# Two grouped attentions: rotations moved to GpSimd, half the shifts to VectorE from PSUM, key norms as scales, maxima spread without diagonals, longer lags and a new task table

### What is the reference?

```python
def _L1_xattn_ref(x, context, Wq, Wk, Wv, Wo, q_norm_w, k_norm_w, ctx_pos, own_pos):
    q = rms_norm((x @ Wq.T).reshape(B, S, 16, 128), q_norm_w).transpose(0, 2, 1, 3)
    kv_in = jnp.concatenate([context, x], axis=1)
    k = rms_norm((kv_in @ Wk.T).reshape(B, T, 4, 128), k_norm_w).transpose(0, 2, 1, 3)
    v = (kv_in @ Wv.T).reshape(B, T, 4, 128).transpose(0, 2, 1, 3)
    q, k = rope(q, own_pos), rope(k, all_pos)       # x * cos + rotate_half(x) * sin
    k, v = jnp.repeat(k, 4, axis=1), jnp.repeat(v, 4, axis=1)
    probs = jax.nn.softmax(einsum('bhqd,bhkd->bhqk', q, k) * 128 ** -0.5, axis=-1)
    return einsum('bhqk,bhkd->bqhd', probs, v).reshape(B, S, 2048) @ Wo.T
# layer 3: the same without concatenate and rope
```

### What was edited?

Both attentions are built by one function. The rotations (`products`, `sums`, `KR`, `QR`) go from VectorE to GpSimd unchanged. In the first attention every second shift goes from GpSimd to VectorE (before: none but in the last unit); in the second one in four stays with VectorE. VectorE's shift reads the maximum from PSUM, GpSimd's from SBUF. Keys are no longer multiplied by their reciprocal norm: it is the scale of ScalarE's copy of the scores and the scalar of VectorE's maximum. The maximum is spread over the partitions by four matmuls whose weights are its broadcast column, against the identity, into a bank of its own, instead of by a diagonal matrix that GpSimd makes; scores have three banks instead of four. The copy to SBUF goes from VectorE to ScalarE. The exponential comes two turns after the shift instead of one, the values one turn after it instead of in the same turn. The next batch's context is loaded in two parts, the first nine key tiles earlier. The table is new; KX3, QX1, KR6 and KR7 move into the next group ("<").

```diff
-        "MX1 RA3", "NB1 Q0 RA4", ... "KX1 KN3 W2", "KR6 N0", "KR7 W0", "NZ0", "KX2 NX0", "", "", "KX3 QX1",
+        "QX1< MX1", "NB1 KR6<", "Q0 KR7<", "RA3", "Q1 RA4 PR0 GP4", "KX3< RA5 GP5", "OX0 QN0 RA6 GA4 GP6",
...
+        "KV8 MX0 QR3 GA13 GP15", "NB0 KN1 KR0 GA14", "QX0 KR1 GA15", "KV9 KR2", "KX0 KV10", "KV11 KR3 N0", "OX1",
+        "Y0 KN2", "KX1 NZ0", "Y1 KR4", "KV12 KR5 W2", "KV13", "KV14", "KX2", "W0 KN3 NX0",
     ),
     False: (
-        ... "KV9 NZ0", "KV10", "OX1 KX0", "Y0 KV11", "Y1 KN2", "KX1 KV12 W2", "KN3", "W0 NX0", "", "KX2", "KX3 QX1",
+        ... "KX0", "KV9", "OX1 KV10", "Y0", "KX1 KV11", "Y1 KN2", "KV12 W2", "KX2", "W0 KN3 NX0",
...
-    SHIFT_LAG, EXP_LAG, VALUE_LAG = KT + 2, KT + 3, KT + 3
+    SHIFT_LAG, EXP_LAG, VALUE_LAG = KT + 2, KT + 4, KT + 5
-    SCORE_BANKS = (0, 1, 4, 5)
+    SCORE_BANKS, MAX_BANK = (0, 1, 4), 5
...
-            if u == UNITS - 1:
-                return t % 2 == 1
-            return not rope and t % 4 == 3
+            return t % 4 == 3 if not rope and u < UNITS - 1 else t % 2 == 1
...                                                     # SP
-                        if g % KVH == KVH - 2 and t == CTILES - 1 and g + KVH < GROUPS:
+                        if g % KVH == KVH - 2 and t in (3, CTILES - 1) and g + KVH < GROUPS:
                             sp.wait_ge(item_ready, number[("KV", g, t)] + 1)
-                            load_context(g // KVH + 1, 0)
-                            load_context(g // KVH + 1, 1)
+                            load_context(g // KVH + 1, 0 if t == 3 else 1)
...                                                     # PE, KX
-                        pe.wait_ge(k_ready, normed_k[("KN", g, k)])
+                        if rope:
+                            pe.wait_ge(k_ready, rotated_k[("KR", g, 2 * k + 1)])
+                        else:
+                            pe.wait_ge(item_free, number[("KV", g, t1 - 1)] + 1)
...                                                     # PE, NB
-                        pe.wait_ge(diag_done, unit_of(g, i) + 1)
-                        pe.matmul(out, m.ones_r[:, :], diag[:, :, :].rearrange("p j n -> p (j n)"),
-                                  start=True, stop=True).then_inc(item_ready, 1)
+                        pe.wait_ge(item_free, number[("MX", g, i)] + 1)
+                        if u:
+                            pe.wait_ge(negb_ok, u)
+                            pe.wait_ge(shifted_dve, shifts[True][KT * u - 1])
+                        for j in range(JG):
+                            ins = pe.matmul(m.ps[:, MAX_BANK, j * P:(j + 1) * P],
+                                            negmax[:, u % 2, j:j + 1].to_broadcast([P, P]), m.ident_r[:, :],
+                                            start=True, stop=True)
+                        ins.then_inc(spread_ok, 1)
...                                                     # PE, scores
-                        if n >= 4:
-                            if (n - 4) % KT:
-                                pe.wait_ge(peaked, peaks(n - 4))
+                        if n >= 3:
+                            if (n - 3) % KT:
+                                pe.wait_ge(peaked, peaks(n - 3))
...                                                     # ACT, keep
+                        if g and G == 0 and t % 4 == 0:
+                            act.wait_ge(k_normed, normed_k[("KN", g - 1, t // 4)])
-                        act.activation(slot(n)[0:r, :], m.ps[0:r, SCORE_BANKS[n % 4], :], ACT.Copy).then_inc(kept, 1)
+                        act.activation(slot(n)[0:r, :], m.ps[0:r, SCORE_BANKS[n % 3], :], ACT.Copy,
+                                       scale=k_rstd[0:r, g % 2, t:t + 1]).then_inc(kept, 1)
+                    def NB(g, i):
+                        act.activation(negb[:, u % 2, :], m.ps[:, MAX_BANK, :], ACT.Copy).then_inc(negb_ok, 1)
...                                                     # POOL, KN
-                        pool.tensor_tensor(rows, rows, k_sq[:, 2, t0:t1].unsqueeze(2).to_broadcast([P, t1 - t0, HD]),
-                                           ALU.mult).then_inc(k_scaled if rope else k_ready, 1)
+                        pool.tensor_tensor(k_rstd[:, (g + 1) % 2, t0:t1], k_sq[:, 1, t0:t1],
+                                           m.nhalf[:, 0:1].to_broadcast([P, t1 - t0]), ALU.pow).then_inc(k_normed, 1)
...                                                     # POOL, products (was DVE), sums likewise
+                        pool.tensor_tensor(bs, rows, sin, ALU.mult)
+                        step(pool.tensor_tensor(bc, rows, cos, ALU.mult))
...                                                     # DVE, highest
-                        dve.tensor_tensor(peak[0:r, :], (slot(n - 1) if t == 1 else peak)[0:r, :],
-                                          m.ps[0:r, SCORE_BANKS[n % 4], :], ALU.max).then_inc(peaked, 1)
+                        dve.scalar_tensor_tensor(out=peak[0:r, :], in0=m.ps[0:r, SCORE_BANKS[n % 3], :],
+                                                 scalar=k_rstd[0:r, u // NG % 2, t:t + 1],
+                                                 in1=(slot(n - 1) if t == 1 else peak)[0:r, :],
+                                                 op0=ALU.mult, op1=ALU.max).then_inc(peaked, 1)
...                                                     # DVE, shift
-                        dve.tensor_tensor(slot(n)[0:r, :], slot(n)[0:r, :], negb[0:r, u % 2, :], ALU.add)\
+                        dve.tensor_tensor(slot(n)[0:r, :], slot(n)[0:r, :], m.ps[0:r, MAX_BANK, :], ALU.add)\
                            .then_inc(shifted_dve, 1)
```

More of the change, by code:

```diff
@@ L717 @@
     True: (
[5 rows of a table removed]
[5 rows of a table added]
     ),
     False: (
-        "MX1", "NB1 Q0", "Q1", "QN0", "W1 OX0", "KV0 QN1", "KV1", "KV2", "KV3", "KV4 KN0", "KV5 N0", "KV6", "KV7 QX0",
-        "MX0 KN1", "NB0 KV8", "KV9 NZ0", "KV10", "OX1 KX0", "Y0 KV11", "Y1 KN2", "KX1 KV12 W2", "KN3", "W0 NX0", "",
-        "KX2", "KX3 QX1",
+        "QX1< MX1", "NB1", "KX3<", "Q0", "", "Q1", "OX0", "KV0 QN0 W1", "KV1", "KV2 QN1", "KV3", "KV4 N0", "KV5 KN0",
+        "KV6 MX0", "NB0 QX0 NZ0", "KV7", "KV8 KN1", "KX0", "KV9", "OX1 KV10", "Y0", "KX1 KV11", "Y1 KN2", "KV12 W2",
+        "KX2", "W0 KN3 NX0",
     ),
@@ L746, in task_of @@
 def task_of(name, g):
+    if name.endswith("<"):
+        return task_of(name[:-1], g - 1)
     return (name.rstrip("0123456789"), g, int(name.lstrip("ABCDEFGHIJKLMNOPQRSTUVWXYZ")))
 def wanted(kind, g, i):
+    if g < 0:
+        return False
     if kind in ("GP", "GA"):
@@ L821, in grouped_attention @@
         q_rows = st.sb("q_rows", [P, QT, REP, HD])
-        k_sq = st.sb("k_sq", [P, 3, KT])
+        k_sq = st.sb("k_sq", [P, 2, KT])
+        k_rstd = st.sb("k_rstd", [P, 2, KT])
         q_sq = st.sb("q_sq", [P, 3, QT * REP])
@@ L827, in grouped_attention @@
         peak = st.sb("peak", [P, 512])
-        negmax = st.sb("negmax", [P, 2, JG])
-        diag = st.sb("diag", [P, JG, P], F32R)
+        negmax = st.sb("negmax", [P, 2, JG], F32R)
         negb = st.sb("negb", [P, 2, 512])
@@ L850, in grouped_attention @@
         (pre0, pre1, pre2, w_hi, w_lo, dstep, pstep, var_ok, nrstd_ok, z_ok,
-         item_ready, item_act, item_free, k_scaled, q_scaled, k_ready, q_normed, diag_done,
+         item_ready, item_act, item_free, k_normed, q_scaled, k_ready, q_normed, spread_ok, negb_ok,
          st_ready, kept, peaked, shifted, exp_done, pv_done, o_done) = [st.sem(n) for n in (
              "pre0 pre1 pre2 w_hi w_lo dstep pstep var_ok nrstd_ok z_ok "
-             "item_ready item_act item_free k_scaled q_scaled k_ready q_normed diag_done "
+             "item_ready item_act item_free k_normed q_scaled k_ready q_normed spread_ok negb_ok "
              "st_ready kept peaked shifted exp_done pv_done o_done").split()]
@@ L880, in run @@
             flat = [task for turn in turns for task in turn]
-            items = [t for t in flat if t[0] in ("PX", "NX", "KV", "Q", "KX", "QX", "OX", "Y", "MX", "NB")]
+            items = [t for t in flat if t[0] in ("PX", "NX", "KV", "Q", "KX", "QX", "OX", "Y", "MX")]
             number = {task: i for i, task in enumerate(items)}
-            acted = {task: i + 1 for i, task in enumerate(t for t in items if t[0] not in ("PX", "Y", "MX", "NB"))}
+            acted = {task: i + 1 for i, task in enumerate(t for t in items if t[0] not in ("PX", "Y", "MX"))}
             weights = [t for t in flat if t[0] == "W"]
@@ L886, in run @@
             normed_k = {task: i + 1 for i, task in enumerate(t for t in flat if t[0] == "KN")}
+            rotated_k = {task: i + 1 for i, task in enumerate(t for t in flat if t[0] == "KR" and t[2] % 2)}
             normed_q = {task: i + 1 for i, task in enumerate(t for t in flat if t[0] == "QN")}
@@ L1117, in NB @@
                     def NB(g, i):
-                        out = begin(("NB", g, i))
-                        pe.wait_ge(diag_done, unit_of(g, i) + 1)
```

(93 more changed lines are left out.)

2 lines of the change are left out of this document (removed), and 7 rows, old and new, of the table GROUP_TURNS.

### Where does the old version spend its time?

How to read it: one execution, slowest core, us unless ns; L and a number is a source line. 1 busy time by engine, 2 the same in 40 slices (tenths; PEclk the granted TensorE clock), 3 DMA queues, 4 the chain that set the end, 5 groups by cost and what they waited for, 6 DMA issues and landing times. The chain is left out here.

```text
span 3830.5 us, 63766 instructions
## 1 busy us (share of the span) xinstructions
PE 3380.6 (88%) x23140; PEld 2868.5 (75%) x23140; DVE 2530.0 (66%) x4777; ACT 2191.4 (57%) x5212; POOL 1855.8 (48%) x1676
## 2 busy tenths in 40 slices
PE   6859959889989989998899999879899899899989
PEld 5658947778778878887666665677788788788878
DVE  7967667777877777774777776335555555555544
ACT  3327736666666666664466666226566566566643
POOL 0021147777767767775121120216566566566634
PEclk8869979999999999998899999789999999999989
DMA  5216420100010010000200000120100100100001
GB/s 178 87 67 221 164 87 16 58 15 21 15 49 23 20 49 15 15 15 27 78 1 36 36 1 1 71 92 21 57 20 15 57 20 15 57 20 16 14 21 41
DMA packets 57175, 175.36 MB, mean 46 GB/s; under 512 B 5860, under 2 KB 27552, under 8 KB 51872
## 3 DMA queue, kind: packets, MB, share of 16 engines
q1 hardware_dynamic: 51008, 131.90, 10.1%
q0 software_dynamic: 3696, 37.68, 2.6%
q10 hardware_dynamic: 2160, 1.71, 0.2%
HBM read 147.14 MB, written 24.13 MB: 45 GB/s over the span
## 5 line engine op out<-in xcount | busy, mean ns | idle before, releaser
L1348 POOL TENSOR_TENSOR a_ring<-a_ring,a_negb 128x512 f32<-128x512 f32 (+1 forms) x790 | 1101.9, 1421 | 21.6 <-DVE a_negb L1516 21.6
L1152 PE MATMUL ps<-a_v_rows,a_ring 128*128 128x129 f32 (+1 forms) x7168 | 962.7, 280 | 143.8 <-ACT a_ring L1272 141.6
L1152 PEld LDWEIGHTS ps<-a_v_rows,a_ring 128*128 128x128 f32 (+1 forms) x7168 | 890.0, 194 | 202.3 <-ACT a_ring L1272 188.4
L1499 DVE TENSOR_TENSOR a_peak<-a_peak,ps 128x512 f32<-128x512 f32 (+1 forms) x768 | 526.4, 685 | 532.2 <-ACT a_ring L1266 514.2
L1266 ACT ACTIVATE a_ring<-ps 128x512 f32<-128x512 f32 (+1 forms) x896 | 533.0, 595 | 423.1 <-PE ps L1142 422.3
L1272 ACT ACTIVATE a_ring<-a_ring 128x512 f32<-128x512 f32 (+1 forms) x896 | 562.4, 630 | 161.9 <-POOL a_ring L1348 111.9
L1140 PE MATMUL ps<-a_qt,a_kt 128*128 128x512 f32 (+1 forms) x896 | 424.9, 474 | 5.1 <-PEq L73 5.1
L1047 PEld LDWEIGHTS ps<-a_wr,a_ct 128*128 128x128 f32 (+1 forms) x2496 | 352.4, 189 | 77.9 <-DVE a_k_rows L1426 28.6
L1047 PE MATMUL ps<-a_wr,a_ct 128*128 128x256 f32 (+1 forms) x2496 | 373.8, 287 | 37.6 <-DVE a_k_rows L1426 19.1
L1142 PE MATMUL ps<-a_qt,a_kt 128*128 128x512 f32 (+1 forms) x896 | 357.7, 399 | 0.0
L1141 PE MATMUL ps<-a_qt,a_kt 128*128 128x512 f32 (+1 forms) x896 | 356.9, 398 | 0.0
(11 more groups left out here) (470 smaller groups left out, 6353.6 us busy)
## 6 DMA issues: line engine op xcount, KB each, us to landing
a_wf<-in_a_wo SPq DMA_DIRECT2D x32, 512.0 KB, 3.6
a_wf<-in_a_wq SPq DMA_DIRECT2D x28, 512.0 KB, 3.5
a_ct<-ctx_hi SPq DMA_DIRECT2D x8, 1090.0 KB, 8.4
a_ct<-ctx_lo SPq DMA_DIRECT2D x8, 1090.0 KB, 10.4
f_we<-in_f_experts SPq DMA_DIRECT2D x8, 1088.0 KB, 9.2
a_wf<-in_a_wkv SPq DMA_DIRECT2D x28, 256.0 KB, 2.6
ctx_hi<-a_ct SPq DMA_DIRECT2D x4, 1602.0 KB, 5.4
ctx_lo<-a_ct SPq DMA_DIRECT2D x4, 1602.0 KB, 9.3
```

The costliest lines, as they stand in the source:

```text
L1152: ins = pe.matmul(m.ps[:, 6 + i // 2, (i % 2) * 256:(i % 2) * 256 + VW], slot(n)[0:r, i * P:(i + 1) * P], v_rows[u // NG % 2][0:r, t, :], ...
L1348: pool.tensor_tensor(slot(n)[0:r, :], slot(n)[0:r, :], negb[0:r, u % 2, :], ALU.add)\
L1499: dve.tensor_tensor(peak[0:r, :], (slot(n - 1) if t == 1 else peak)[0:r, :], m.ps[0:r, SCORE_BANKS[n % 4], :], ALU.max).then_inc(peaked, 1)
```

### What were the times without the change?

| of the kernel before | |
|---|---|
| median of 3 runs | 3826.23 us (3816.22 to 3828.28) |
| profiled execution, its time | 3832.22 us |
| span of the profile | 3830.5 us |
| PE busy (TensorE matmul) | 3380.6 us, 88% |
| DVE busy | 2530.0 us, 66% |
| ACT busy | 2191.4 us, 57% |
| POOL busy | 1855.8 us, 48% |
| running maximum, L1499, DVE, 128x512, scores read from PSUM | 685 ns each |
| diagonals, L1337, POOL, 128x512 | 1105 ns each, 64 of them |
| first attention (with rotation) | about 560 to 1790 us of the span |
| second attention (without) | about 2590 to 3700 us of the span |

### Faster or slower?

Run time went down by 4.6%.

The changed kernel takes 3644.76 us (median of 4, 3641.37 to 3649.70) against 3822.83 us of the kernel before (4 runs beside it): a ratio of 0.9536, 95% interval 0.9515 to 0.9556. It is 178 us faster, where 118 us were forecast; the time lies 10 us under the low end of the range.

What follows compares the result with a forecast made beforehand. TensorE was taken to bound both attentions, so only its idle time could be gained: 3826 - 105 - 5 - 15 + 5 + 3 = 3709 us. The prediction was 3708 us, range 3655 to 3785 us.

Steps and rivals of the forecast that it cites:

- the diagonals: Both attentions: their 25.4 us wait becomes a shorter one for the reduction, gaining about 15 us.
- the division of work between VectorE and GpSimd: First attention: some 225 shifts leave GpSimd, products come to it; it stays about as busy, off the path, no gain.
- The rival that I named: First attention: GpSimd's products hold exponentials and score banks 0.2 us in each of 480 turns; about 3870 us; slower had 0.08.
- The values' wait for the exponential: TensorE's idle, 58.3 us in the first attention, 83.3 us in the second; three quarters would go, about 105 us.
- the weights queued behind the context: ScalarE's 8.6 us wait once a batch, part of the 105 us; earlier loading cures the first attention, halves the second.
- What the clock gave back: TensorE's clock of 0.90 in the stretch where it stands once a batch: about 5 us more gain.
- The three score banks: TensorE tied closer to the maximum, two turns of slack instead of three: 5 us of loss.
- the ends: The longer lag costs a few us at each end; 3 us of loss in the sum.

### Why was the prediction wrong in size?

The direction was right, and so was the frame: TensorE bounds both attentions, and nearly all of the gain was its waiting time. The sum said 118 us, 178 us were measured. Two steps failed: the diagonals, priced at 15 us, and the division of work between VectorE and GpSimd, priced at nothing. A third, the longer lags, came out near its number in part by luck.

**The diagonals: 15 us forecast; with only them put back the changed kernel lost 98.5 us.** I had priced them by the wait of the one matmul that reads them (25.4 us in the first attention, 15.2 us in the second). What they cost is more than that: GpSimd works in order, and the multiplication that makes them waits for VectorE's reduction of the maxima, 123.7 us in the first attention of that run. Shifts and rotations of GpSimd that need no maximum stand behind it. TensorE paid 39.0 us more at the matmul that spreads the maxima (50.6 against 11.6) and 42.9 us more at the transposes of rotated keys (52.4 against 9.5). The figure of 98.5 us holds beside rotations on GpSimd and beside the new table, which puts the first keys' rotation one turn behind the unit's diagonals and two turns ahead of the transposes; in the old table it stood ahead of those diagonals. What the diagonals cost in the kernel before was not run by itself.

**The division between VectorE and GpSimd: called off the path, wrong; with only it put back 56.1 us were lost.** VectorE was to get less work and did (942.0 to 766.4 us busy in the first attention), GpSimd was to stay about as busy and came out lower (927.5 to 822.8 us), but busy time was the wrong thing to look at. With rotations on VectorE, busy 923 of 1214 us, the transposes of keys waited 44.5 us for them in weight-load rows (9.5 us with rotations on GpSimd). In the kernel before they waited 1.8 us, and with only the longer lags and the new table on it 8.1 us, so this is not a wait that the division took from the kernel before: it comes up once the spreading matmul's wait is gone. The new table leaves the first keys two turns between rotation and transpose instead of seven; that this is part of it is not shown by a run. The rival that I named, GpSimd's products holding up shifts, did not come: GpSimd's shifts held exponentials for 5.0 us in the whole first attention.

**The values' wait for the exponential, with the weights queued behind the context: 105 us forecast, about 104 us measured, by errors that offset each other.** The longer lags and the new table, put alone on the kernel before, gave 85.8 us (3823.95 to 3738.16 us), and with only the old context load put back into the changed kernel 18.5 us were lost; 104.3 us is the sum of these two, taken on different kernels. The wait itself went almost whole, from 141.6 to 8.7 us in matmul rows with lags and table alone, where three quarters were forecast; but part of it came back as a longer wait of the spreading matmul (66.4 to 108.0 us in weight-load rows). And beside the rest of the change the longer lag is needed only in the first attention: with the old lags put back into the changed kernel the first lost 106.6 us, the second 6.9 us, though the prediction took the larger part of the wait, 83.3 of 141.6 us, from the second. ScalarE's longest wait for weights in the second attention fell from 8.6 to 5.8 us, a third and not the half that I gave it; in the first its waits for weights fell from 14.3 to 1.3 us in total, none of them longer than 1.5 us before. What the clock gave back was not taken apart.

**The terms are not independent.** With the lags put back alone 110.4 us were lost, with the division alone 56.1 us, with both 123.2 us. A shift on VectorE stands behind a running maximum that waits for ScalarE's copy, and with the short lag ScalarE's exponential waited for just that shift, 211.4 us in the first attention. With the short lags the new division is worth 12.8 us, with the long ones 56.1 us. The single losses of lags, division, context load and diagonals add to 283.4 us, over a gain of 178 us, so no percentage of the gain belongs to one of them.

**The three score banks** were given 5 us of loss, and the ends 3 us. No run isolates the banks; the first attention's later start cost 12.5 us, a term that was not in the sum.

The main cause of the measured 178 us is that TensorE waits much less behind work that other engines do in order: in the first attention its time without weight loads fell from 252.8 to 138.1 us, which is 114.7 of the 116.2 us gained there. The largest single parts are the longer lags (110.4 us lost without them, 67.1 us where the old division is put back too) and the removal of the diagonals from GpSimd's order (98.5 us lost with them). The cause of the second attention's 73.9 us stays open in the main. With old lags and old division together it was still 70.5 us shorter than before; the diagonals cost 13.8 us and the context load 8.1 us there when put back singly, and lags with table alone gave 34.6 us. What is left is the table, the key norms as scales, the shift from PSUM, the three banks, or overlap of these. The new table was never taken away by itself, so how much of the gain needs it is not shown.

### What carries over to other kernels?

Price an operation on an engine that works in order by what stands behind it, and not only by the wait of its reader: find the rows in which that engine itself waits (here GpSimd, 118.3 us at the diagonals in the first attention of the kernel before), and ask what comes next in its order and who needs it soon. The length of that wait is no price by itself: put back, the diagonals cost 86.5 us in the attention with rotations behind them and 13.8 us in the other, where GpSimd stood longer (221.5 against 123.7 us). Slack in turns between two stages can be the condition for moving work to another engine: here the new division was worth 12.8 us with the short lags and 56.1 us with the long ones. A wait that vanishes after a change with several parts need not have gone by the part that was meant for it; put that part back and look at each stage. Where TensorE bounds, count its gaps in weight loads; matmul busy time hid about a quarter of them here.

### What did the runs show of the hardware?

- ScalarE's copy of 128x512 from PSUM took 596 ns with no scale and 689 ns with a scale taken per partition from SBUF. VectorE's maximum took 685 ns as two-input operation and 749 ns with the scalar column. The prediction's sum had neither as a term. ScalarE was busy 847.0 of 1146.3 us and VectorE 766.4 us in the first attention of the changed kernel, so both had room.
- VectorE's shift in the second attention took 769 ns with both inputs in SBUF and 678 ns with the maximum in PSUM. GpSimd's shift in the first attention took 1442 ns before, 1414 ns with the rotations and shifts put back where they were, and 1295 ns in the changed kernel. The Trainium skill (SBUF — State Buffer, "Who interferes with whom") says that a VectorE instruction with two SBUF inputs contends with a GpSimd instruction that reads SBUF, and one with a single SBUF input doesn't. These durations go the way it says.
- A product of the key rotation, 128x512, took 1140 ns on VectorE beside a GpSimd full of shifts and 1221 ns on GpSimd: hardly a loss in the move. The running maximum of the same shape, which reads its scores from PSUM, took VectorE 685 ns.
- Four matmuls of 128 columns with a broadcast column as weights took 282 ns each in the records and replaced one of 512 columns at 472 ns. In the second attention, with 96 more of them, the busy time of the weight loads rose from 888.6 to 902.3 us.
